# Slot-attention rounds: factors spread by one matmul each from a masked tile, and another order of VectorE's step

## The edit

The four matmuls of 128 columns into RMSB, and the four into SUMB, become one matmul of 512 columns each. For this `fac_row` has 512 columns: VectorE multiplies the turned factors, repeated four times, by the mask `own_tile`, and `pick` takes the place of `sel` in the rounds. The masks are built once at the start. The copy `w_hi` is made by ScalarE. In VectorE's step `pre` stands right behind `rn`, `diff` ahead of the attention sum's factor, and `zd` ahead of `fac_row`.

```diff
--- before.py
+++ after.py
@@ -130,7 +130,11 @@
         stat = sb("stat", [P, NQ])
         fac = sb("fac", [P, NQ])
         fac_hl = sb("fac_hl", [P, 2 * NQ], f32r)
-        fac_row = sb("fac_row", [P, P], f32r)
+        fac_row = sb("fac_row", [P, S], f32r)
+        own_tile = sb("own_tile", [2 * NQ, NT, P])
+        tile_of = sb("tile_of", [2 * NQ, NT])
+        pick_sum = sb("pick_sum", [P, 2])
+        pick = sb("pick", [P, 2, P], f32r)
         rms_b = sb("rms_b", [M, S])
         score = work[0:M, 2:4, :]
         smax = sb("smax", [M, 2])
@@ -190,6 +194,7 @@
             "pads_zeroed ident_zeroed ident_ready mask_set mask_ready ones_ready powers_ready")
         selsum_ready, sel_ready, fac_set, row_zeroed, cwrow_zeroed = sems(
             "selsum_ready sel_ready fac_set row_zeroed cwrow_zeroed")
+        tile_ready, own_ready, picks_summed, pick_ready = sems("tile_ready own_ready picks_summed pick_ready")
         vlo_zeroed = sem("vlo_zeroed")
         idle_ready, cols_done, cols_copied, bias_sum, bias_ready = sems(
             "idle_ready cols_done cols_copied bias_sum bias_ready")
@@ -355,6 +360,11 @@
                                  ACT.Copy).then_inc(cwrow_zeroed, 1)
             act.wait_ge(ctx_turned, 1)
             nc.scalar.activation(ctx_t[:], bank[3][:, 0:B * M], ACT.Copy).then_inc(ctx_copied, 1)
+            act.wait_ge(tile_ready, 1)
+            nc.scalar.activation(own_tile[:], tile_of[:].unsqueeze(2).broadcast_to([2 * NQ, NT, P]),
+                                 ACT.Copy).then_inc(own_ready, 1)
+            act.wait_ge(picks_summed, 2)
+            nc.scalar.activation(pick[:], pick_sum[:].unsqueeze(2).broadcast_to([P, 2, P]), ACT.Copy).then_inc(pick_ready, 1)
 
             def first_slots(b):
                 act.wait_ge(ln_turned, b + 1)
@@ -401,6 +411,12 @@
                 fill()
                 if on(1, STEPS - 1):
                     candidate(k - 1, (b - 1) % 2)
+                if on(0, LAST):
+                    if lo == 0:
+                        act.wait_ge(in_ffn, 64)
+                        act.wait_ge(sum_spread, 1)
+                    part = bass.ds(k * WPART, WPART)
+                    nc.scalar.activation(w_hi[:, part], w_ffn[:, part], ACT.Copy).then_inc(w_hi_ready, 1)
                 if on(0, STEPS - 1):
                     if on(1, STEPS - 1):
                         act.wait_ge(rn_ready, k)
@@ -542,6 +558,12 @@
             dve.wait_ge(ident_ready, 1)
             nc.vector.tensor_tensor(sel_sum[:], ident[:, 0:NQ], ident[:, NQ:2 * NQ],
                                     ALU.add).then_inc(selsum_ready, 1)
+            nc.vector.reduce_sum(tile_of[:], ident[0:2 * NQ, 0:2 * NQ].rearrange("p (q j) -> p j q", j=NT),
+                                 AX.X).then_inc(tile_ready, 1)
+            nc.vector.reduce_sum(pick_sum[:, 0:1], ident[:, 0:2 * NQ].rearrange("p (h w j) -> p w h j", w=2, j=NT)[:, 0],
+                                 AX.XY).then_inc(picks_summed, 1)
+            nc.vector.reduce_sum(pick_sum[:, 1:2], ident[:, 0:2 * NQ].rearrange("p (h w j) -> p w h j", w=2, j=NT)[:, 1],
+                                 AX.XY).then_inc(picks_summed, 1)
             dve.wait_ge(selsum_ready, 1)
             nc.vector.tensor_copy(sel[:], sel_sum[:].unsqueeze(2).broadcast_to([P, NQ, P])).then_inc(sel_ready, 1)
 
@@ -675,17 +697,12 @@
                                             ALU.mult, ALU.mult).then_inc(nmax_ready, 1)
                 if on(1, STEPS - 2):
                     reset(k - 1)
+                    argument(k - 1)
                 fill(0)
                 if on(-2, STEPS - 3):
                     dve.wait_ge(sq_summed, k + 3)
                     nc.vector.tensor_scalar(stat[:, 0:NT], SMALL[:, 0:NT], 1.0 / D, RMS_EPS,
                                             ALU.mult, ALU.add).then_inc(rms_arg, 1)
-                if on(0, LAST):
-
-                    if lo == 0:
-                        dve.wait_ge(in_ffn, 64)
-                    part = bass.ds(k * WPART, WPART)
-                    nc.vector.tensor_scalar(w_hi[:, part], w_ffn[:, part], 1.0, None, ALU.mult).then_inc(w_hi_ready, 1)
                 if on(-1, STEPS - 2):
                     p = (b + 1) % 2
                     dve.wait_ge(exp_ready, k + 2)
@@ -694,9 +711,10 @@
                     weights_low(k, b % 2, lo == 0)
                 if lo == STEPS - 1:
                     reset(k - 1)
-                if on(1, STEPS - 1):
                     argument(k - 1)
                 fill(1)
+                if on(1, STEPS - 3):
+                    difference(k - 1, (b - 1) % B)
                 if on(-1, STEPS - 2):
                     dve.wait_ge(attn_summed, k + 2)
                     nc.vector.tensor_scalar(stat[:, NT:NQ], SMALL[:, NT:NQ], SUM_EPS, None, ALU.add).then_inc(sum_arg, 1)
@@ -716,16 +734,18 @@
                 if lo == STEPS - 2:
                     first_norm_variances()
                 elif on(1, STEPS - 3):
-                    difference(k - 1, (b - 1) % B)
+                    scaled_difference(k - 1, (b - 1) % B)
                 if on(-2, STEPS - 2):
                     if lo == -2:
                         dve.wait_ge(row_zeroed, 1)
+                        dve.wait_ge(own_ready, 1)
                     dve.wait_ge(fac_turned, k + 3)
-                    nc.vector.tensor_copy(fac_row[0:2 * NQ, :], SMALL[0:2 * NQ, P:2 * P]).then_inc(row_ready, 1)
+                    nc.vector.tensor_tensor(fac_row[0:2 * NQ, :].rearrange("p (j t) -> p j t", t=P),
+                                            SMALL[0:2 * NQ, P:2 * P].unsqueeze(1).broadcast_to([2 * NQ, NT, P]),
+                                            own_tile[:], ALU.mult).then_inc(row_ready, 1)
                 if lo == STEPS - 2:
                     difference(k - 1, (b - 1) % B)
                 elif on(1, STEPS - 3):
-                    scaled_difference(k - 1, (b - 1) % B)
                     new_slots(k - 1, (b - 1) % B)
                 fill(2)
 
@@ -1056,18 +1076,12 @@
                 if on(-2, STEPS - 2):
                     pe.wait_ge(row_ready, k + 3)
                 if on(-2, STEPS - 3):
-                    for j in range(NT):
-                        last = nc.tensor.matmul(RMSB[:, j * P:(j + 1) * P], sel[:, j, :], fac_row[:],
-                                                start=True, stop=True)
-                    last.then_inc(rms_spread, 1)
+                    nc.tensor.matmul(RMSB[:], pick[:, 0, :], fac_row[:], start=True, stop=True).then_inc(rms_spread, 1)
                 if lo == -2:
                     pe.wait_ge(keys_ready, 1)
                     scores(0)
                 if on(-1, STEPS - 2):
-                    for j in range(NT):
-                        last = nc.tensor.matmul(SUMB[:, j * P:(j + 1) * P], sel[:, NT + j, :], fac_row[:],
-                                                start=True, stop=True)
-                    last.then_inc(sum_spread, 1)
+                    nc.tensor.matmul(SUMB[:], pick[:, 1, :], fac_row[:], start=True, stop=True).then_inc(sum_spread, 1)
                 if lo == -1:
                     scores(1)
                 if on(0, STEPS - 1):
@@ -1079,6 +1093,7 @@
 
             pe.wait_ge(ones_ready, 1)
             pe.wait_ge(sel_ready, 1)
+            pe.wait_ge(pick_ready, 1)
             def value_weights():
                 idle(bank[7], 4)
                 turn_gru(1)
```

## The computation

```python
# x (4, 512, 128), ctx (4, 77, 128); slots of batch b are 512 tokens of x
slots = layernorm(x)
k, v = rmsnorm(ctx) @ Wk.T, rmsnorm(ctx) @ Wv.T
for _ in range(3):
    q = rmsnorm(slots) @ Wq.T
    attn = softmax(q @ k.T * D ** -0.5, axis=slots)      # over the 512 slots
    attn = attn / (sum(attn, axis=ctx) + 1e-6)           # a factor for each slot
    slots = gru_cell(attn @ v, slots, wih, whh, bih, bhh)
x = x + slots
# then a mixture of experts on layernorm(x), 8 experts, top 2, plus a shared one
x = x + shared(layernorm(x)) + moe(layernorm(x))
```

## Baseline

| what | value |
| --- | --- |
| median of three runs | 257.56 us |
| the profiled execution | 255.97 us |
| its span in the trace | 254.2 us |
| TensorE matmuls, busy | 234.4 us (92%) |
| VectorE, busy | 206.2 us (81%) |
| ScalarE, busy | 169.1 us (67%) |
| GpSimd, busy | 109.5 us (43%) |
| chain that ended last: TensorE, VectorE | 47%, 20% |
| `w_hi` copy on VectorE (L688) in the rounds | 415 ns, one a step |
| high-part copy of 128x512 on ScalarE (L373) | 616 ns |

### Its profile

How to read it: one execution, slowest core, us unless ns; L and a number is a source line. 1 busy time by engine, 2 the same in 40 slices (tenths; PEclk the granted TensorE clock), 3 DMA queues, 4 the chain that set the end, 5 groups by cost and what they waited for, 6 DMA issues and landing times.

```text
span 254.2 us, 3976 instructions
## 1 busy us (share of the span) xinstructions
PE 234.4 (92%) x1181; PEld 184.8 (73%) x1181; DVE 206.2 (81%) x499; ACT 169.1 (67%) x310; POOL 109.5 (43%) x95
## 2 busy tenths in 40 slices
PE   7898999999999999999888989999699996999993
PEld 5655688888888888866566767887477883778871
DVE  6578868888898888998999998879977799565561
ACT  4674577777677777757758368675496746667770
POOL 6535543545534545022258541644506455025640
PEclk9999999999999999999999999999999999799999
DMA  6950000000000000000000000100001000001001
GB/s 183 329 144 3 0 0 4 0 0 1 0 0 0 0 0 3 0 0 4 0 1 0 0 1 3 41 0 4 0 0 41 0 0 0 0 0 43 3 0 41
DMA packets 7934, 5.39 MB, mean 21 GB/s; under 512 B 435, under 2 KB 7407, under 8 KB 7919
## 3 DMA queue, kind: packets, MB, share of 16 engines
q1 hardware_dynamic: 6687, 4.62, 6.4%
q10 hardware_dynamic: 1232, 0.59, 0.9%
HBM read 4.16 MB, written 1.05 MB: 21 GB/s over the span
## 4 chain that ended last, share of the span: by engine, by line
PE 47%; DVE 20%; issue 20%; POOL 8%; ACT 2%; DMA 1%; DVEq 0%; POOLq 0%; ACTq 0%
PE bank L949 11%; PE bank L951 10%; PE bank L950 10%; POOL g_lo L334 7%; DVE work L932 3%; PE bank L1042 3%; PE bank L1027 3%; DVE xn_tok L578 2%; PE bank L1068 2%; PE bank L1060 2%; DMA x_tok<-in_x_dram 1%; POOL ln_r L273 1%; DVE bn L556 1%; DVE zd L626 1%; PE bank L957 1%
## 5 line engine op out<-in xcount | busy, mean ns | idle before, releaser
L334 POOL TENSOR_TENSOR g_lo<-work,g_hi 128x512 fp32r<-128x512 f32 x40 | 52.4, 1315 | 71.9 <-ACT g_hi L494 71.6
L494 ACT ACTIVATE g_hi<-work 128x512 fp32r<-128x512 f32 x72 | 45.3, 629 | 19.2 <-DVE work L932 18.6
L932 DVE TENSOR_TENSOR work<-work,bank 128x512 f32<-128x512 f32 x64 | 43.7, 683 | 17.6 <-ACT work L520 16.8
L520 ACT ACTIVATE work<-bank 128x512 f32<-128x512 f32 x72 | 42.4, 592 | 19.6 <-PE bank L951 13.8
L949 PE MATMUL bank<-in_lo,w_hi 128*128 128x512 f32 (+1 forms) x72 | 30.6, 425 | 3.0 <-DVE work L932 3.0
L949 PE MATMUL bank<-g_lo,w_hi 128*128 128x512 f32 x72 | 29.6, 411 | 1.8 <-POOL g_lo L334 1.0
L951 PE MATMUL bank<-in_hi,w_hi 128*128 128x512 f32 (+1 forms) x72 | 28.9, 401 | 0.0
L950 PE MATMUL bank<-in_hi,w_lo 128*128 128x512 f32 (+1 forms) x72 | 28.8, 401 | 0.0
L950 PE MATMUL bank<-g_hi,w_lo 128*128 128x512 f32 x72 | 28.7, 398 | 0.0
L951 PE MATMUL bank<-g_hi,w_hi 128*128 128x512 f32 x72 | 28.6, 398 | 0.0
L859 DVE TENSOR_TENSOR g_lo<-work,g_hi 128x512 fp32r<-128x512 f32 x32 | 22.4, 699 | 2.7 <-ACT g_hi L494 2.6
(11 more groups left out here) (154 smaller groups left out, 553.9 us busy)
## 6 DMA issues: line engine op xcount, KB each, us to landing
x_tok<-in_x_dram SPq DMA_DIRECT2D x4, 256.0 KB, 4.7
w_ffn<-in_L_ffn_Wu_dram SPq DMA_DIRECT2D x1, 1024.0 KB, 7.5
out_dram<-h_t SPq DMA_DIRECT2D x4, 256.0 KB, 2.3
w_ffn<-in_L_ffn_W_dram SPq DMA_DIRECT2D x2, 128.0 KB, 6.3
gru_nat<-in_L_xattn_gru_wih_dram ACTq DMA_DIRECT2D x1, 192.0 KB, 4.0
gru_nat<-in_L_xattn_gru_whh_dram ACTq DMA_DIRECT2D x1, 192.0 KB, 4.2
ctx_tok<-in_ctx_dram SPq DMA_DIRECT2D x1, 154.0 KB
wk_nat<-in_L_xattn_Wk_dram ACTq DMA_DIRECT2D x1, 64.0 KB, 3.1
```

The source lines that it names most:

```text
L334: nc.gpsimd.tensor_tensor(g_lo[:, f % HLR, :], gc[:, f % GR, :], g_hi[:, f % HLR, :].bitcast(fp32), ALU.subtract).then_inc(g_lo_ready, 1)
L494: nc.scalar.activation(g_hi[:, f % HLR, :], src[:, f % GR, :], ACT.Copy).then_inc(g_hi_ready, 1)
L520: nc.scalar.activation(g[:, f % GR, :], UP[f % UPR][:], ACT.Gelu).then_inc(gelu_done, 1)
L932: nc.vector.tensor_tensor(gc[:, f % GR, :], g[:, f % GR, :], CB[e % 2][:], ALU.mult).then_inc(scaled, 1)
```

## Forecast, written ahead of the run

The prediction took a loop through TensorE and VectorE, closing through fac_row, to bound the rounds; 0.40 us later minus 0.15 us shorter gave 0.25 us a step, 2.7 us over eleven steps: 260.2 us, range 255.0 to 264.0.

## Measured

The edit cost 5.4% of the run time.

The changed kernel took 271.09 us (median of four runs, 269.03 to 273.26) against 256.76 us before (median of four, 255.79 to 261.91). The ratio is 1.054, with a 95% interval of 1.044 to 1.065: slower by 14 us.

The account below looks back on a forecast made before the run.

Parts of the forecast that it names:

- starts at the same time: In the rounds, the widened fac_row was expected to start as before, 5.83 us after attn, so ending 0.40 us later.
- The sum: VectorE ahead of fac_row: zd adds 0.6 us, pre 0.1, diff about 0.25; against it w_hi's 0.3 and idle about 0.55.
- `diff` was to wait 0.25 us for the tanh: On VectorE in each step, diff in its new place waits about 0.25 us for a tanh of 0.72 us.
- the copy `w_hi`: In each step, its move to ScalarE, which has room between tanh and hn, frees 0.3 us on VectorE.
- The wider `fac_row`: In each step, a 512-column multiply out of PSUM takes 0.68 us like pre, where the copy took 0.28 us.
- The way from it to the next `attn`: In each step, the single matmul shortens the way from fac_row to rms_b by only 0.1 to 0.15 us.
- The net of 0.25 us a step: In the rounds, 0.40 us later minus 0.15 us shorter way; over eleven steps 2.7 us more.
- TensorE's saved time: In each step, fewer matmuls save TensorE 0.37 us, but this turns into waiting for fac_row.
- The new tiles at the start cost little: Ahead of the rounds, the new tiles were expected to cost little; no figure was given.
- The strongest way to the other side: In the rounds, the masked row is there when scores end, TensorE keeps 0.37 us a step, 4 us in all: 253.5 us.

## Afterwards

### Why the prediction was wrong

The change makes the kernel 5.4% slower (1.044 to 1.065), and the main cause is that it moved VectorE's instructions so that one of them waits in every step for GpSimd's 1.28 us subtraction `in_lo`, which makes the low part of the slots. VectorE's cast `fac_hl` of 128x8 elements, the high parts of the factors, took 1.01 us in place of 0.17 us. With VectorE's old order put back alone a step fell from 8.60 to 7.72 us, and with GpSimd's `in_lo` cut to 8 columns, and otherwise only a zeroing added ahead of the steps, to 7.88 us; before the change it was 7.66 us. With the old order in the rounds and the cast `sel` ahead at the start, while the masked row, the single matmuls and ScalarE's `w_hi` stayed, the kernel took 258.92 us, a ratio of 1.003 (0.998 to 1.009) to the kernel before.

- The forecast was 260.2 us, in a range of 255.0 to 264.0; measured were 271.09 us. The direction was right, the size was not: 2.7 us more were forecast, 14 came.
- The step that failed: `fac_row` "starts at the same time". It started 6.59 us behind `attn`, not 5.83. The sum counted VectorE's instructions at their old durations and had no term for GpSimd. With `pre` ahead of it, `stat`, VectorE's argument for the RMS factor, came 0.79 us later behind `attn`; GpSimd's power `pow`, which waits for it, took 0.33 us more, and `in_lo`, which follows, ended 5.84 in place of 4.71 us behind `attn`, while the cast was reached at 4.86. With `in_lo` cut to 8 columns, `fac_row` started 5.88 us behind `attn`: of VectorE's own instructions the net of the sum was right within 0.05 us.
- Its single terms were less exact than that net. `diff` was to wait 0.25 us for the tanh, and began 0.06 us behind the end of the instruction ahead of it; the copy `w_hi`, whose leaving was to give 0.3 us, had taken 0.41. Both would have brought `fac_row` forward, and it came 0.05 us later, so other terms erred the other way: that the net came so close was in part luck.
- The wider `fac_row` was forecast at 0.68 in place of 0.28 us, and took 0.67. The way from it to the next `attn` was forecast 0.1 to 0.15 us shorter, and became 0.21 us shorter. The net of 0.25 us a step compares with 0.22 us where `in_lo` was cut to 8 columns. The mechanism was there, and it was a quarter of the loss of a step, 0.94 us.
- TensorE's saved time was to turn into waiting for `fac_row`. It did in part: in each step in the middle of the rounds the changed kernel's matmuls sat idle 0.23 us for `fac_row`, and 0.40 us for the factors that the late cast held up. With the old order back, `fac_row` began 0.12 us earlier behind `attn`, lasted 0.40 us longer, and the way from it to `attn` was 0.22 us shorter: a step of 7.72 us, 0.06 us over that of before.
- "The new tiles at the start cost little" was wrong too, for the most part by the same cause. The cast `sel`, which builds the matrices that pick a tile's factors, slid from 0.16 us ahead of a GpSimd zeroing to 0.27 us behind it, took 2.55 in place of 0.77 us, and the first `bn_stats`, the statistics that the first normalisation waits for, started 1.90 us later. With `sel` put ahead again it took 0.77 us, and the first `attn` came 1.5 us earlier, 1.1 us later than before the change.
- The strongest way to the other side, a VectorE that gains so much by the new order that 253.5 us come out, was not seen in any run: with the order changed alone in the kernel before, a step grew from 7.66 to 8.31 us, and the time to 264.88 us (ratio 1.009 to 1.040).
- Two things stay open. The code behind the rounds is unchanged, and took 145.2 in place of 143.7 us. The mean granted clock of TensorE there was 0.98 in place of 0.99, and over the other kernels the time mostly went with it: 143.7 us at 0.99 with the old order back, 145.3 at 0.98 with the new order alone, 147.1 at 0.96 with `sel` ahead; but one took 142.1 at 0.98 and one 143.6 at 0.97, so the cause is not shown. Which part of the new order could stay without the meeting was not settled: with `stat` alone moved ahead of `pre` the cast was short, but `diff` took 1.56 in place of 0.69 us, and a step stayed at 8.63 us.

The Trainium skill, page "SBUF — State Buffer", section "Who interferes with whom", states the rule behind this: VectorE and GpSimd share a pair of ports as an exclusive lock; copies and casts in a two-port mode hold it, and an instruction with two SBUF inputs contends with a GpSimd instruction that reads SBUF; the second one waits until the first has ended. The traces agree for the long instructions, with the cast's end 0.03 us behind `in_lo`'s, with `diff` at 1.56 us beside `in_lo`, and with `in_lo` at 1.57 us where `diff` was first. They differ for the small one: `diff`, with two SBUF inputs, began 0.64 us inside `pow` (128x4 elements, 1.45 us) and took 0.69 us, as if nothing were there. The measurement decides: `pow` does not hold VectorE up for the time that the profile gives it. The same section says that a VectorE instruction with at most one SBUF input outside these modes does not contend, and the trace agrees: with VectorE's old order `pre` out of PSUM took 0.68 us, all but 0.08 us of it beside `in_lo`, which took 1.28 us.

### What to carry to other kernels

Before moving an instruction of VectorE, lay GpSimd's long instructions over the new timeline and ask of each VectorE instruction under them where its inputs lie. One that reads PSUM for its second input fits there (`pre`, 0.68 us, and `in_lo` beside it 1.28 us, both unharmed). One with two SBUF inputs (`diff`, 0.69 us became 1.56) or a plain SBUF cast (0.17 us became 1.01) waited to the end of `in_lo`, however small it was. An engine's low busy share says nothing of this, and a median far from the minimum of a small instruction is its sign in a trace (171 and 1014 ns for this cast).

### What the runs showed of the hardware

- The meeting also lengthens GpSimd's instruction where VectorE's is first: the zeroing of `vals_hi` took 1.92 us behind the cast `sel` and 1.38 us ahead of it; `in_lo` took 1.57 us behind `diff`, 1.47 us behind `g_lo`, and 1.28 us alone. An edit of some 0.4 us on VectorE at the start decided which engine waits, and so 1.8 us of the cast.
- GpSimd's small `pow` (128x4 elements) is lengthened by VectorE, but did not lengthen VectorE's instructions. It took 1.01 us with VectorE's old order back and 1.45 us where `g_lo`, with two SBUF inputs, had begun 0.09 us ahead of it. `g_lo` itself, begun 0.30 us behind `pow` before the change, took 0.67 us in both cases.
- A wait of TensorE at the start was followed by a lower clock in some runs and not in others. Four of the kernels have the same start, and TensorE's matmuls had no work for 1.8 to 2.6 us until 10.1 us. The granted clock from 10 to 15 us was 0.69 with the old order back, 0.66 with `in_lo` cut to 8 columns, 0.66 with `stat` ahead of `pre`, and 1.00 in the changed kernel, whose wait was the longest. The first `attn` came at 29.8, 30.1 and 30.0 us in the first three, and at 28.6 us in the last.
